# A decoder block on one core: work moved between engines, and reordered, at three seams between stages

**Profiler page.** How to read it: one execution, slowest core, us unless ns; L and a number is a source line. 1 busy time by engine, 2 the same in 40 slices (tenths; PEclk the granted TensorE clock), 3 DMA queues, 4 the chain that set the end, 5 groups by cost and what they waited for, 6 DMA issues and landing times.

```text
span 999.1 us, 20071 instructions
## 1 busy us (share of the span) xinstructions
PE 968.1 (97%) x7632; PEld 608.8 (61%) x7632; DVE 738.6 (74%) x1171; ACT 644.0 (64%) x1380; POOL 252.2 (25%) x446
## 2 busy tenths in 40 slices
PE   4999999999999999999999998999999999999998
PEld 3877665555555555555544764444444699999997
DVE  7579769999999999999923786788887644455542
ACT  5653357777777777777778334788888744454443
POOL 6521123332222322232244110111113222222210
PEclk9999989999999999999999998999999999999999
DMA  6996762232323131313524896244441111221001
GB/s 205 318 352 226 248 197 72 71 106 66 110 65 104 54 99 59 99 56 105 171 87 137 282 349 211 85 132 139 146 129 35 51 56 64 64 64 59 23 25 43
DMA packets 78272, 124.01 MB, mean 124 GB/s; under 512 B 10624, under 2 KB 51872, under 8 KB 73120
## 3 DMA queue, kind: packets, MB, share of 16 engines
q1 hardware_dynamic: 78176, 122.73, 37.6%
HBM read 72.48 MB, written 49.17 MB: 122 GB/s over the span
## 4 chain that ended last, share of the span: by engine, by line
PE 88%; DVE 8%; ACT 1%; issue 1%; DMA 0%; POOL 0%; SPq 0%; ACTq 0%; DVEq 0%
PE bank L862 20%; PE bank L841 18%; PE bank L717 11%; PE bank L698 10%; PE bank L699 9%; PE bank L700 9%; DVE mx L1219 7%; PE bank L690 3%; PE bank L896 3%; PE bank L725 2%; PE bank L685 2%; PE bank L738 1%; ACT probs L1104 1%; DVE nx_mem L1205 1%; DVE probs L1212 1%
## 5 line engine op out<-in xcount | busy, mean ns | idle before, releaser
L1104 ACT ACTIVATE probs<-bank 128x512 f32<-128x512 f32 (+3 forms) x1024 | 455.1, 527 | 122.4 <-PE bank L841 116.9
L1219 DVE TENSOR_REDUCE mx<-bank 128x2 f32<-128x1024 f32 (+5 forms) x416 | 433.8, 1083 | 43.8 <-PE bank L717 27.6
L841 PE MATMUL bank<-q_st,k_st 64*128 64x512 f32 (+3 forms) x1024 | 289.7, 430 | 5.7 <-ACT probs L1104 3.1
L841 PEld LDWEIGHTS bank<-q_st,k_st 64*128 64x128 f32 x1024 | 136.7, 186 | 181.4 <-ACT probs L1104 166.4
L862 PE MATMUL bank<-probs,nx_mem 128*32 128x512 f32 (+3 forms) x2048 | 231.4, 529 | 2.2 <-ACT probs L1104 2.0
L717 PE MATMUL bank<-k_st,q_st 62*128 62x154 f32 (+4 forms) x1280 | 228.3, 351 | 4.3 <-DVE mx L1219 2.1
L717 PEld LDWEIGHTS bank<-k_st,q_st 62*128 62x128 f32 x1280 | 145.8, 190 | 49.5 <-DVE mx L1219 29.6
L1566 POOL TENSOR_SCALAR_AFFINE_SELECT probs<-probs 128x256 f32<-128x256 f32 x256 | 103.8, 407 | 206.2 <-ACT probs L1104 205.5
L1575 POOL TENSOR_TENSOR oN<-oT,rs 128x256 f32<-128x256 f32 x64 | 41.6, 650 | 215.8 <-DVE rs L1315 215.8
L1151 ACT ACTIVATE hT<-bank,b_sb 128x512 f32<-128x512 f32 x64 | 44.2, 690 | 70.4 <-PE bank L700 70.4
L1457 DVE TENSOR_TENSOR hT_lo<-hT,hT_hi 128x512 fp32r<-128x512 f32 x64 | 42.7, 687 | 57.3 <-ACT hT_hi L1154 56.4
(11 more groups left out here) (122 smaller groups left out, 1276.4 us busy)
## 6 DMA issues: line engine op xcount, KB each, us to landing
q_st<-q_parts SPq DMA_DIRECT2D x48, 256.0 KB
q_st<-qx_parts SPq DMA_DIRECT2D x48, 256.0 KB
xt<-in_x_dram SPq DMA_DIRECT2D x16, 512.0 KB, 5.9
q_parts<-probs SPq DMA_DIRECT2D x16, 512.0 KB, 4.8
k_parts<-probs SPq DMA_DIRECT2D x16, 512.0 KB, 3.9
k_st<-k_parts SPq DMA_DIRECT2D x32, 256.0 KB
qx_parts<-probs SPq DMA_DIRECT2D x16, 512.0 KB, 6.7
v_aug<-vst_mem SPq DMA_DIRECT2D x8, 544.0 KB, 4.3
```

The source lines that it names most:

```text
L841: pe.matmul(bank[:, score_bank(a, use), 0:n], keys_of(a, v0)[rows, i // 2, P * kb:P * kb + P], q_st[w][rows, i // 2, lo:lo + n], start=Tru ...
L1104: act.activation(probs[:, use % NPT, 0:n], bank[:, score_bank(a, use), 0:n], ACT.Exp, scale=SCALE).then_inc(a.exp_done, 1)
L1219: dve.tensor_reduce(mx[:, par, part].rearrange("p (j y) -> p j y", j=2)[:, :, blocks.start:blocks[-1] + 1:blocks.step], banks[:, :, 0:len( ...
```

**Timings so far.**

| | before |
|---|---|
| time, median (range) | 1000.5 us (998.65 to 1004.6) |
| profiled execution: its time, its span | 1000.77 us, 999.1 us |
| busy: TensorE, VectorE, ScalarE, GpSimd | 97%, 74%, 64%, 25% |
| TensorE busy in 0 to 25 us, 620 to 680 us, 760 to 800 us | 10.69, 58.80, 37.62 us |
| granted clock in 100 to 150 us, in 620 to 680 us | 0.93, 0.93 |
| ScalarE casts of cT_hi in the last steps of XA | 0.69 and 0.79 us |
| VectorE normalization, w1_lo (each of two), nT_lo (the pair) there | 1.68, 1.16, 1.65 us |

**Computes.**

```python
nx = _ln(x, ln1_scale, ln1_bias)
q, k, v = heads(nx @ W_qkv)
x = x + attend(q, k, v, causal) @ W_self_out
nx = _ln(x, ln2_scale, ln2_bias)
q = heads(nx @ W_q); k, v = heads(encoder_output @ W_kv)
x = x + attend(q, k, v, None) @ W_cross_out
nx = _ln(x, ln3_scale, ln3_bias)
return x + relu(nx @ W1 + b1) @ W2 + b2
```

**Patch.** Start: VectorE, not ScalarE, evacuates the first transposed tokens into nxT, and ScalarE makes nxT_hi from the bank directly; the second half's statistics are split around this, and GpSimd makes wv_lo before the second standard deviation. SA to C to XA: the cross key stacks of the first three head groups are issued ahead of or between the stores of the first residual sums; in `first_tiles` the turn of the first group comes ahead of the next max tile of the second group instead of right behind the last one. End of XA: ScalarE does exponentials alone; VectorE evacuates and rounds the first tokens, GpSimd casts both context halves and copies w2, the transposes come one step earlier, and TensorE runs the first feature product ahead of the last weighting, in the other of the two banks.

```diff
+            def ahead_c():                                   # SyncE
+                for v in range(2):
+                    keys_x(v)
+                sums_c(0, 0, True)
+                keys_x(2)
+                sums_c(0, 1, True)
...
             def first_tiles(a, tiles, ring):                 # TensorE; VectorE likewise with negate
                 for v, n in tiles:
+                    if v == 1 and n == a.M0:
+                        turn(a, 0, 0, ring)
                     max_tile(a, v, 0, n, ring)
-                    if v == 1 and n == a.M0 - 1:
-                        turn(a, 0, 0, ring)
...
-                if step == 5:                                # TensorE, XA
+                if step == 4:
                     transposes(E, 0, 0, 2)
+                if step == 8:
+                    pe.wait_ge(XA.exp_done, XA.SB + 4 * 4 * B * XA.NS - 2)
+                    pe.wait_ge(w_low, 2)
+                    pe.wait_ge(nxT_low, 2)
+                    features_e(0, 0, 0)
...
-            scaled(A, 0, 0, 0, 0)                            # ScalarE, start
-            for k in range(KC):
-                tokens_high(0, 0, k)
+            for k in range(KC):
+                act.wait_ge(A.nxT_ready, k + 1)
+                act.activation(nxT_hi[:, 0, k, :], bank[:, k, :], ACT.Identity, bias=lnb_sb[:, 0, k:k + 1],
+                               scale=lns_sb[:, 0, k:k + 1]).then_inc(nxT_high_a, 1)
...
-                if step in (3, 5):                           # ScalarE, XA
-                    context_high(0, 1, step // 4)
-                if step == 6:
-                    scaled_e(0, 0)
-            attention(XA, ahead_e)
+            attention(XA, lambda step: None)
...
-            act.copy(w2_hi, w2_sb[:, :, :]).then_inc(w_high, 1)
...
-            moments_a(0, 1)                                  # VectorE, start
+            dve.wait_ge(A.x_in[1], 16)
+            bn_stats(xt, 1, range(2))
             for k in range(KC):
+                dve.wait_ge(A.tp_ready, k + 1)
+                dve.tensor_scalar(nxT[:, 0, k, :], bank[:, k, :], lns_sb[:, 0, k:k + 1], lnb_sb[:, 0, k:k + 1],
+                                  ALU.mult, ALU.add).then_inc(A.nxT_ready, 1)
+            for k in range(KC):
                 tokens_low(0, 0, k)
+            moments(A, xt, 1, 1, range(2, TT))
...
-                if step in (6, 8):                           # VectorE, XA
-                    context_low(1, 1, step // 8)
-                if step in (3, 5):
-                    k = step // 4
+                if step in (4, 5):
+                    k = step - 4
                     dve.tensor_tensor(w1_lo[:, k, :], w1_sb[:, k, :], w1_hi[:, k, :].bitcast(F32), ALU.subtract).then_inc(w_low, 1)
...
-                if step == 4:
+                if step == 3:
                     normalize(E, xn, 0, 0)
-                if step == 2 * XA.NS - 1:
+                if step == 6:
+                    for k in range(KC):
+                        dve.wait_ge(E.tp_ready, k + 1)
+                        dve.tensor_scalar(nxT[:, 0, k, :], bank[:, 2 + k, :], lns_sb[:, 2, k:k + 1], lnb_sb[:, 2, k:k + 1],
+                                          ALU.mult, ALU.add).then_inc(E.nxT_ready, 1)
+                    for k in range(KC):
+                        dve.tensor_copy(nT_hi[:, 0, k, :], nxT[:, 0, k, :]).then_inc(nxT_high, 1)
                     scaled_low(0, 0)
...
-                if step in (-3, -2):                         # GpSimd, XA
-                    k = step + 3
+                if step in (-3, -2, -1, 0):
+                    hf, k = divmod(step + 3, KC)
...
-                if step == 5:
-                    biased_e(0, 0)
+                if step == 8:
+                    pool.wait_ge(XA.st_ready, 4 * XA.NS * 4 * B)
+                    pool.tensor_copy(w2_hi, w2_sb[:, :, :]).then_inc(w_high, 1)
             attention(XA, ahead_e)
+            biased_e(0, 0)
```

More of the change, by code:

```diff
@@ L575, in sums_c @@
                     load_dense(C, x, self_ctx, b + 1, hf)
[L577 to L584, removed]
             def keys_x(v):
@@ L589, in keys_x @@
                 load_stacks(XA, v, 0, "k")
+            def ahead_c():
[4 more added lines that the diff above has]
+                sums_c(0, 1, True)
+            attention(SA, first_c, ahead_c)
             def products_c(b, hf):
@@ L612, in _ @@
                 products_c(2, hf)
-                keys_x(2 + hf)
                 if hf:
+                    keys_x(3)
                     load_stacks(XA, 2, 0, "q")
@@ L958, in ahead_e, with features_e @@
                     project_e(0, 0, step, 2)
-                if step == 5:
+                if step == 4:
                     transposes(E, 0, 0, 2)
+                if step == 8:
[3 more added lines that the diff above has]
+                    features_e(0, 0, 0)
+            def features_e(n, hf, f):
+                pe.wait_ge(h_evac, 2 + FC * n + f - 1)
+                product(bank[:, 1 - f % 2], [(w1_hi[:, k, P * f:P * f + P], w1_lo[:, k, P * f:P * f + P],
+                                              nT_hi[:, hf, k, :], nT_lo[:, hf, k, :]) for k in range(KC)]
+                        ).then_inc(h_ready, 1)
             attention(XA, ahead_e)
@@ L970, in dense_e @@
                     for f in range(FC):
[L971 to L974, removed]
+                        if n or f:
+                            features_e(n, hf, f)
                         if f in PROJECT_AT and ahead:
@@ L996, in _ @@
             pe.wait_ge(XA.exp_done, XA.SB + 4 * 4 * B * XA.NS)
-            pe.wait_ge(w_low, 2)
             for b in range(B - 1):
@@ L1131, in scaled_e @@
                     act.copy(nT_hi[:, hf, k, :], nxT[:, hf, k, :]).then_inc(nxT_high, 1)
-            def ahead_e(step):
-                if step in (3, 5):
-                    act.wait_ge(XA.st_ready, 4 * XA.NS * (4 * B - 3))
-                    context_high(0, 1, step // 4)
-                if step == 6:
-                    act.wait_ge(XA.st_ready, 4 * XA.NS * (4 * B - 1))
-                    scaled_e(0, 0)
-            attention(XA, ahead_e)
+            attention(XA, lambda step: None)
             def dense_e(b, more):
@@ L1150, in dense_e @@
                             act.wait_ge(h_lo, FC * n + f + 1)
-                            act.activation(hT[:, f % HRING, :], bank[:, f % 2, :], ACT.Relu, bias=b1_sb[:, f:f + 1]).then_inc(h_evac, 1)
+                            act.activation(hT[:, f % HRING, :], bank[:, 1 - f % 2, :], ACT.Relu, bias=b1_sb[:, f:f + 1]).then_inc(h_evac, 1)
                         if f:
@@ L1158, in dense_e @@
                         scaled_e(n + 1, 1 - hf)
-            act.wait_ge(w_high, 1)
-            act.copy(w2_hi, w2_sb[:, :, :]).then_inc(w_high, 1)
             for b in range(B - 1):
@@ L1188, in _, with bn_stats, moments @@
                     dve.sem_inc(a.oC_ready[hf], 1)
-            def moments(ph, src, n, hf):
+            def bn_stats(src, hf, ts):
+                for t in ts:
+                    last = dve.bn_stats(stats[:, hf, t, :], src[:, hf, t, :])
+                return last
+            def moments(ph, src, n, hf, ts=range(TT)):
                 if src is xn:
                     dve.wait_ge(ph.xn_done, 2 + 2 * n + 2)
-                for t in range(TT):
-                    last = dve.bn_stats(stats[:, hf, t, :], src[:, hf, t, :])
-                last.then_inc(ph.stat_done, 1)
+                bn_stats(src, hf, ts).then_inc(ph.stat_done, 1)
                 dve.wait_ge(ph.stat_done, n + 1)
@@ L1239, in first_tiles @@
                 for v, n in tiles:
+                    if v == 1 and n == a.M0:
+                        negate(a, 0, 0, ring)
                     max_tile(a, v, 0, n, ring)
-                    if v == 1 and n == a.M0 - 1:
-                        negate(a, 0, 0, ring)
             def moments_a(b, hf):
@@ L1292, in _ @@
             heads_low(1)
-            moments_a(0, 1)
+            dve.wait_ge(A.x_in[1], 16)
+            bn_stats(xt, 1, range(2))
+            dve.wait_ge(w_norm, 16 * 2)
             for k in range(KC):
+                dve.wait_ge(A.tp_ready, k + 1)
+                dve.tensor_scalar(nxT[:, 0, k, :], bank[:, k, :], lns_sb[:, 0, k:k + 1], lnb_sb[:, 0, k:k + 1],
+                                  ALU.mult, ALU.add).then_inc(A.nxT_ready, 1)
+            for k in range(KC):
+                dve.wait_ge(A.nxT_ready, k + 1)
                 tokens_low(0, 0, k)
+            moments(A, xt, 1, 1, range(2, TT))
             heads_low(2)
@@ L1440, in ahead_e @@
                     moments(E, xn, 0, 0)
-                if step == 4:
+                if step == 3:
                     dve.wait_ge(XA.pv_done, PROBS_STEPS + (4 * B - 2) * XA.NS)
                     normalize(E, xn, 0, 0)
-                if step == 2 * XA.NS - 1:
+                if step == 6:
                     dve.wait_ge(XA.st_ready, 4 * XA.NS * (4 * B - 1))
+                    for k in range(KC):
```

(25 more changed lines are left out.)

**Estimate beforehand.** The prediction took TensorE, busy 97% of the span, to bound the kernel, with gains only at three seams where it waits or runs at half clock. 1000.5 - 0 - 1.7 - 1.3 = 997.5 us, range 994 to 1001.5.

**Effect.** Change in run time: -0.32%.

| | before | after |
|---|---|---|
| median of 20 runs each (range) | 999.14 us (995.84 to 1004.6) | 995.66 us (993.68 to 999.31) |
| ratio, 95% interval | | 0.9968 (0.9953 to 0.9983) |
| profiled execution: time, span | 1000.77, 999.1 us | 995.61, 993.9 us |
| busy: TensorE, VectorE, ScalarE, GpSimd | 968.1, 738.6, 644.0, 252.2 us | 962.8, 740.0, 638.0, 256.7 us |
| granted clock, mean over the span | 0.990 | 0.995 |

The kernel became faster by 0.32%, some 3.2 us (1.7 to 4.7).

The account below looks back on a forecast made before the run.

Parts of the forecast that it names:

- The end of stage C: End of the cross query projection: moving the transpose of row maxima behind the projection saves 1.7 us, wait and half clock.
- The end of the cross attention: Last exponentials of the cross attention: taking token work and two casts off ScalarE saves 1.3 us of a possible 3.5.
- strongest way to a slower kernel: VectorE and GpSimd finish later, the feature product holds TensorE up; 2 to 4 us lost, 1003 us; slower: chance 0.09.
- The start: First tokens: nxT_hi straight from the bank wins about 0.5 us, later normalization can cost as much; net nothing.
- the key loads issued earlier: Cross key loads: TensorE nowhere waited for them, so issuing them earlier brings nothing.

**Why the forecast of 997.5 us held, and which of its terms were off.**

The main cause of the gain is the transpose of row maxima near the end of stage C (the cross query projection), which now comes behind the next four projection matmuls. With only this put back into the changed kernel, the time was 999.01 us and the ratio 0.9999 (0.9982 to 1.0017), against 0.9968 (0.9953 to 0.9983) for the whole change. Before, TensorE waited 1.03 us for VectorE's maximum right there and ran the four projection matmuls behind it in 3.37 us, at half clock (granted 0.50); now the transpose waits for nothing and the four take 1.98 us. The other parts brought less: 1.1 us at the end of the cross attention, nothing to be seen for the loads, and a loss of some 0.6 us, not settled, at the start. These sizes come from the traces of eight kernels: before, after, four with one part of the change alone and two with one part left out.

- The forecast took 1000.5 us for the kernel before, the median of three runs, and subtracted 0 + 1.7 + 1.3 = 3.0 us. Over 20 runs that kernel has a median of 999.14 us; the changed one took 995.66 us, and by the ratio it is 3.2 us faster (1.7 to 4.7). So the time was forecast 1.8 us too high, 1.4 us of it by the starting point, and the saving nearly to size. That the saving fits so well is in part luck: its three terms missed by about +0.8, -0.2 and -0.6 us, and that cancels.
- The end of stage C was entered with 1.7 us: the wait of 1.0 and half of the 1.4 that full clock would save, on the condition that the clock holds. It held there in all three traces with the new order and fell in all five with the old one: 2.47 us in the traces of the kernels before and after. The mechanism was right; the term was too small by 0.8 us. What it left out is that the later transpose also brings its maxima later: in the trace of the changed kernel the first scores wait 0.80 us for their load, in the two other traces with the new order they do not.
- The end of the cross attention, where token work went from ScalarE to VectorE and GpSimd, was entered with 1.3 us of a possible 3.5, a figure given without its working (the work named adds up to 4.12 us, the wait to be ended was 1.97 us). It is 1.1 us: 22.93 to 22.96 us in three traces with this part, where the kernel before took 23.99. The two reasons given for so little are what the trace shows: transposes waiting for the normalization (0.79 us) and TensorE waiting for nT_lo, the rounding remainder that VectorE makes last (0.49 us). The forecast's strongest way to a slower kernel was that the feature product, put ahead of the last weighting, would hold TensorE up by 2 to 4 us; it did so by that 0.49 us, less than the 1.97 us wait that it replaced.
- The start was entered with nothing: half a microsecond won on the first product and as much lost on the later normalization. In the traces both pieces are off. The first product starts 4.48 to 4.58 us behind the first transposes; with the old start it is 4.64 to 4.65 us in three traces and 5.17 to 5.18 us in two, so the gain is 0.1 us against most and 0.3 us on the mean. The second transposes start 8.63 to 8.99 us behind the first, with the old start 8.07 to 8.21 us: 0.7 us lost on the mean. With the durations behind them, the next product comes 0.6 us later on the mean of eight traces. The times do not resolve it: with the old start put back into the changed kernel the ratio is 0.9976 (0.9956 to 0.9997), with only the start changed 1.0009 (0.9987 to 1.0030).
- That the key loads issued earlier bring nothing agrees with what was measured: alone they gave 1.0006 (0.9983 to 1.0029), and no wait of TensorE for them stood in the trace before. An effect of a microsecond either way is not ruled out.

What stays open: with only the transpose of the maxima moved, in the kernel before, the ratio was 0.9991 (0.9970 to 1.0012), which allows the 2.4 us of its traced stretch but does not show them. In the traced execution 1.5 us went to a half clock behind the old wait at the end of the cross attention, a wait that the whole change no longer has. Whether the two parts help each other in this way on the average is not shown: with only the end of the cross attention changed the ratio was 0.9990 (0.9969 to 1.0011), and with everything but the start changed 0.9976, hardly more than the two gains together.

**What to carry to other kernels.**

A wait of TensorE costs more than its own length when the matmuls behind it run at half clock; so look not only at idle time but at the duration of the rows right behind it. When an engine that runs its program in order must wait for the engine it has just fed, put a piece of work that is ready between the two: here a projection moved ahead of a transpose saved 2.4 us, where taking 4.1 us of work off ScalarE at the end of the cross attention saved 1.1. And read a seam between stages in several traces before sizing it: a stretch at half clock that comes and goes moved the lead in a single pair of traces by 2.5 us, nearly as much as the whole change.

**What the runs showed of the hardware.**

The lower clock level (1.2 GHz of 2.4) came in two ways. At the end of stage C it came in all five traces in which the transpose of the maxima stands ahead of the projection, after waits of 0.79 and 1.03 us with 0.56 us of matmuls between them, and in none of the three in which it stands behind, where the 0.79 us wait is followed by the projection. Elsewhere it came in some executions and not in others. At the beginning of the self attention, behind one and the same 1.03 us wait, the granted clock over 136 to 144 us was 0.57 in the kernel before, 1.00 in the kernel after and 0.79 in the changed kernel with the old start. The Trainium skill, "TensorE: Matmul & The Clock Gate", Part 1: The HAM clock gate, says that the monitor behind the clock runs free and does not start anew with the kernel, so that the place of the change of clock varies between runs. These three figures agree. At the end of the cross attention, behind a wait of 1.96 to 1.97 us, the clock fell in one of four traces. Over 35 executions of the kernel before, the mean granted clock lay between 0.986 (up to 1004.5 us) and 0.996 (down to 993.57 us): the spread of its times goes with it.

At the start the granted clock is no guide to the durations. It reads 1.00 over 16 to 25 us in all eight traces, while eight transposes there took from 1.07 to 1.94 us, and the same 512-column matmul took 0.63 us at 22.63 us in the changed kernel with the old place of the transpose of the maxima and 0.39 to 0.41 us from 20.61 us on in the kernel after. 0.63 us is what such a matmul took at a granted clock of 0.50 at the end of the cross attention. What these rows ran at, the profile does not settle.

A subtraction on VectorE took longer while GpSimd was at work. The w2_lo subtraction (its tile stands as nxT_lo in the rows) before and then after, and the GpSimd row beside the latter, from the timelines:

```profile
787.19 2.25 DVE L1475 TENSOR_TENSOR nxT_lo<-w_sb,nxT_hi 128x2048 fp32r<-128x2048 f32 x1
```

```profile
782.67 2.41 POOL L1651 TENSOR_TENSOR xt<-xn,b_sb 128x1024 f32<-128x1024 f32 x1
...
783.38 3.85 DVE L1492 TENSOR_TENSOR nxT_lo<-w_sb,nxT_hi 128x2048 fp32r<-128x2048 f32 x1
```

It takes 1.60 us more when it starts 1.70 us before GpSimd ends (782.67 + 2.41 - 783.38), as if it had stood still until then. It took 3.83 to 3.85 us in all four kernels with the new end of the cross attention and 2.25 us in the four with the old one, where GpSimd was idle beside it. The Trainium skill, "SBUF — State Buffer", Who interferes with whom, says that a VectorE instruction with two SBUF inputs contends with a GpSimd instruction that reads SBUF, that the shared ports are an exclusive lock, and that the order of issue decides who blocks. These rows agree. TensorE has no wait over 0.1 us from 780 to 835 us in the kernel after, so it cost nothing to be seen. The nT_lo pair, on the path, went the other way: 1.65 us before with GpSimd scaling the attention output beside it (0.94 us from 782.00), 1.28 us after with GpSimd idle.
